# First MoE products in float32 from the un-normalised x, and the scan's last sums in its own layout

**Profile.** The page is one execution under the profiler, slowest core; times in us unless marked ns, Lnnn a source line. Parts: engine busy times, 40 slices in busy tenths (PEclk is TensorE's granted clock), DMA queues, the critical chain, the costliest instruction groups (busy, mean ns, idle before and its releaser), DMA issues.

```text
span 70.2 us, 1694 instructions; the slowest of 8 cores (69.5 to 70.3 us)
## 1 busy us (share of the span) xinstructions
PE 64.3 (92%) x605; PEld 53.3 (76%) x607; DVE 46.2 (66%) x90; ACT 51.5 (73%) x112; POOL 58.3 (83%) x67
## 2 busy tenths in 40 slices
PE   4999889869999999999999969999999999999930
PEld 1368458546898999999895229999899999999820
DVE  4118993897969999999996565539553538264720
ACT  3367489888999699999999987995084956574200
POOL 2039995789999999999679999999999999999200
PEclk9999999999999999999999999999999999999999
DMA  0989999999989999999820000000000000000002
GB/s 2 217 142 243 279 343 294 350 340 329 299 305 393 335 361 336 301 319 348 327 104 0 0 0 0 0 9 0 0 0 0 9 0 0 0 0 9 0 0 75
DMA packets 2584, 10.65 MB, mean 152 GB/s; under 512 B 520, under 2 KB 1032, under 8 KB 2320
## 3 DMA queue, kind: packets, MB, share of 16 engines
q1 hardware_dynamic: 2432, 10.52, 47.1%
q10 hardware_dynamic: 144, 0.02, 0.2%
HBM read 10.41 MB, written 0.13 MB: 150 GB/s over the span
## 4 chain that ended last, share of the span: by engine, by line
PE 55%; ACT 29%; DVE 8%; issue 4%; POOL 0%; ACTq 0%; DVEq 0%; POOLq 0%
PE ps L1076 15%; ACT dA L519 8%; PE ps L1110 8%; PE ps L1083 8%; PE ps L855 6%; PE ps L951 4%; PE ps L1100 4%; ACT early L536 3%; PE ps L966 3%; ACT ET L513 2%; DVE ch L664 2%; DVE ch L668 2%; ACT ET L530 2%; ACT early L530 2%; ACT L451 2%
## 5 line engine op out<-in xcount | busy, mean ns | idle before, releaser
L328 POOL TENSOR_TENSOR diagA<-ident,Aneg 128x256 f32<-128x256 f32 x14 | 8.2, 612 | 3.6 <-DVE Aneg L656 3.6
L825 DVE TENSOR_TENSOR softplus<-softplus,ps 128x384 f32<-128x384 f32 x8 | 4.4, 552 | 8.8 <-ACT softplus L619 7.1
L855 PE MATMUL ps<-zeros 128*128 128x512 bf16 x24 | 8.4, 464 | 1.1 <-POOL zeros L309 0.9
L519 ACT ACTIVATE dA<-dt,Aneg 128x127 f32<-128x127 f32 x28 | 8.9, 395 | 0.0
L744 DVE TENSOR_TENSOR_SCAN X<-dA,ps 128x512 f32<-128x512 f32 x7 | 8.5, 1216 | 0.5 <-PE ps L966 0.5
L619 ACT ACTIVATE softplus<-ps 128x384 f32<-128x384 f32 x8 | 3.8, 491 | 6.6 <-PE ps L1083 6.5
L370 POOL TENSOR_TENSOR ET<-ET,duT 128x512 f32<-128x512 f32 x6 | 7.6, 1275 | 0.1
L387 POOL TENSOR_TENSOR early<-wgu,early 128x384 f16<-128x384 f32 x8 | 7.2, 916 | 0.0
L966 PEld LDWEIGHTS ps<-Bh,ET 128*128 128x128 f32 x56 | 6.9, 192 | 0.2 <-issue 0.2
L1076 PE MATMUL ps<-xhi,early 128*128 128x128 f16 x96 | 6.7, 219 | 0.3 <-ACT xhi L609 0.3
L966 PE MATMUL ps<-Bh,ET 128*128 128x1 f32 x56 | 6.9, 244 | 0.0
(11 more groups left out here) (158 smaller groups left out, 165.0 us busy)
## 6 DMA issues: line engine op xcount, KB each, us to landing
wgu<-w_gu SPq DMA_DIRECT2D x8, 768.0 KB, 17.6
wd<-w_dn SPq DMA_DIRECT2D x2, 1536.0 KB, 19.5
pk<-first SPq DMA_DIRECT2D x1, 257.5 KB, 3.1
xzs<-xz SPq DMA_DIRECT2D x1, 256.0 KB, 4.5
pk<-later SPq DMA_DIRECT2D x1, 193.0 KB, 5.1
xrs<-xr SPq DMA_DIRECT2D x1, 128.0 KB, 15.7
out<-softplus SPq DMA_DIRECT2D x1, 128.0 KB, 1.9
ident<-eye SPq DMA_DIRECT2D x1, 64.0 KB, 3.0
```

The costliest lines, as they stand in the source:

```text
L328: nc.gpsimd.tensor_tensor(diagA[:, h, i:i + PAIR, :], ident[:, :].unsqueeze(1).to_broadcast([P, PAIR, P]), Aneg[:, h * NS + PAIR * s:h * N ...
L519: ins = nc.scalar.activation(dA[:, n - PAIR, h, 1:], dt[:, h, T + 1:], ACT.Exp, scale=Aneg[:, h * NS + n:h * NS + n + 1])
L855: ins = mm(ps[:, bank, :], zeros[:, :].to_broadcast([P, P]), zeros[:, :].to_broadcast([P, 512]), start=True, stop=True, skip_group_check=True)
```

**Old kernel.**

| what | value |
|---|---|
| median of 3 runs | 72.16 us (72.14 to 72.31) |
| the profiled execution: time, span of its slowest core | 72.08 us, 70.3 us |
| TensorE busy / ScalarE / VectorE / GpSimd, of the span | 92% / 73% / 66% / 83% |
| granted TensorE clock | 0.997 to 1.0 on every core |
| in the chain that ended last: TensorE / ScalarE / VectorE | 55% / 29% / 8% |
| first product of gate 0 starts / last down product ends | 41.91 us / 67.41 us |
| GpSimd busy from 44 to 62 us | 18.0 us of 18 |
| VectorE busy from 44 to 62 us | 9.6 us of 18 |

**Computes.**

```python
def mamba(ctx, z):                       # z = layernorm(x), 4 x 256 x 256; inner width 256, 16 states
    x = silu(causal_conv4(ctx @ in_proj.T) + conv_b)
    dt_low, B, C = split(x @ x_proj.T, [8, 16, 16])
    dt = softplus(dt_low @ dt_proj.T + dt_b)
    state = state * exp(dt * A) + (dt * x) * B      # along time
    y = sum_over_states(state * C) + D * x
    return y * silu(z)

def moe(x):                              # 32 experts, 96 units each, top 8
    w = softmax of the top 8 of x @ gate.T, zero elsewhere
    g, u = x @ w_gate, x @ w_up          # per expert
    return (silu(g) * u * w) @ w_down

x = x + tanh(g_xattn) * mamba(ctx, layernorm(x))
x = x + tanh(g_ffn) * moe(layernorm(x))
```

**Modification.** Gate and up of chunk 0 and gate of chunk 1 are computed in float32 from the un-normalised x with a column of ones behind it, which gives the sum of each weight row. The mean times that sum is taken off behind the product, on VectorE, and the reciprocal root is multiplied in: into gate 0 and gate 1, and, for up 0, into the router's weights. The logits come from x with a centred router matrix, made by TensorE during the scan. To have x with channels on partitions, the last two pairs of states are summed in the scan's layout (`YT`), and the rest of the sum is copied and turned in. x is transposed once for the statistics, and its normalised form is transposed back for the other chunks. Chunks 0 and 1 of down are split like the others. The splits of ScalarE and GpSimd are reordered, most of the products of zeros behind the scan's fifth step fall away, and `states(1)` stands ahead of `both_exponents(3)`. The host transposes the x that is added.

```diff
             full_decay(1, 0)
+            full_decay(1, 1)
             act.wait_ge(tail_psum, 1)
             for h in range(H):
                 nc.scalar.activation(tail[:, h, :], ptail[:, h * T:(h + 1) * T], ACT.Identity,
                                      bias=dt[:, h, T:T + 1]).then_inc(tail_ready, 1)
-            full_decay(1, 1)
             cut(1)
             act.wait_ge(duT_psum, 1)
...
                 act.wait_ge(gu_in[c], 16)
-                if c in (4, 5):
+                if c in (5, 6):
                     act.wait_ge(S_ready, STEPS - 1)
-                elif c >= 6:
-                    act.wait_ge(y_added, STEPS)
+                elif c == 7:
+                    act.wait_ge(y_added, 4)
...
-            split_high_half(0, 0)
-            hist_decay(3)
+            split_high_half(1, 1)
             own_decay(4)
             own_decay(5)
-            split_high_half(0, 1)
+            hist_decay(3)
+            split_high_half(2, 0)
             hist_decay(4)
             own_decay(6)
             own_decay(7)
-            split_high_half(1, 0)
+            split_high_half(2, 1)
             hist_decay(5)
             own_decay(8)
             own_decay(9)
-            split_high_half(1, 1)
+            split_high_half(3, 0)
             hist_decay(6)
             own_decay(10)
             own_decay(11)
...
             nc.scalar.activation(ez[:, :, :], ez[:, :, :], ACT.Exp, scale=-1.0).then_inc(z_sigmoid, 1)
...
-            split_high_half(2, 0)
-            split_high_half(2, 1)
-            act.wait_ge(tg_ready, 1)
-            act.wait_ge(szT_psum, 1)
-            nc.scalar.activation(szT[:, :], pszT, ACT.Identity, scale=tg[:, 0:1]).then_inc(szT_ready, 1)
-            split_high(3)
+            split_high_down(0)
+            act.wait_ge(y_added, STEPS - 2)
+            nc.scalar.activation(Yt[:, :], Y, ACT.Copy).then_inc(Y_kept, 1)
+            split_high_half(3, 1)
+            act.wait_ge(gate_centred, 1)
+            nc.scalar.activation(gate_c[:, :], pgate_c, ACT.Copy).then_inc(gate_kept, 1)
+            split_high_down(1)
             split_high(4)
 
             act.wait_ge(x_mean, 1)
             nc.scalar.activation(lv2[:, :], mv2[:, 1:2], ACT.Ln, bias=eps[:, 0:1]).then_inc(x_log, 1)
             act.wait_ge(x_log, 1)
             nc.scalar.activation(rs2[:, :], lv2[:, :], ACT.Exp, scale=-0.5).then_inc(x_rstd, 1)
-            split_high_down(WHOLE)
-
+            split_high_down(2)
+            act.wait_ge(nmx_ready, 1)
+            act.wait_ge(lg_kept, 1)
+            act.wait_ge(x_rstd, 1)
+            nc.scalar.activation(ex[:, :], lg[:, :], ACT.Exp, scale=rs2[:, 0:1], bias=nmx[:, 0:1]).then_inc(ex_ready, 1)
+
+            def weight_sums(c, w):
+
+                act.wait_ge(up_ready if w else g_ready, c + 1)
+                sums = ps[:, w * SUMS + c, 0:CM * WIDE].rearrange("p (i t) -> p i t", i=CM)[:, :, T]
+                nc.scalar.activation(wsum[:, 2 * c + w, :], sums, ACT.Copy, scale=-1.0).then_inc(wsum_kept, 1)
+
+            act.wait_ge(row_psum, 1)
+            nc.scalar.activation(row[:, :, :].rearrange("p a t -> p (a t)"), prow, ACT.Copy).then_inc(row_kept, 1)
+            weight_sums(0, 0)
+            weight_sums(0, 1)
             act.wait_ge(xnT_psum, 1)
             nc.scalar.activation(xhi[:, 0, :], pxT(0), ACT.Copy).then_inc(xhi0_ready, 1)
-            nc.scalar.activation(xnT[:, 0, :], pxT(0), ACT.Copy).then_inc(xnT_kept, 1)
-            split_high(5)
-            act.wait_ge(nmx_ready, 1)
-            nc.scalar.activation(ex[:, :], lg[:, :], ACT.Exp, bias=nmx[:, 0:1]).then_inc(ex_ready, 1)
+            weight_sums(1, 0)
+            act.wait_ge(xn_ready, 1)
+            nc.scalar.activation(x2[:, :], xp, ACT.Copy).then_inc(x2_kept, 1)
+            nc.scalar.preload_act_table_set("silu_and_others")
 
             def silu(c):
                 act.wait_ge(g_ready, c + 1)
-                if c >= 2:
+                if c < 2:
+                    act.wait_ge(g_scaled, c + 1)
+                else:
                     act.wait_ge(h_done, c - 1)
-                nc.scalar.activation(sg[:, c % 2, :], G(c), ACT.Silu).then_inc(silu_done, 1)
+                nc.scalar.activation(sg[:, c % 2, :].rearrange("p (i t) -> p i t", i=CM), blocks(c, 0),
+                                     ACT.Silu).then_inc(silu_done, 1)
 
             def hidden_high(c):
                 act.wait_ge(h_done, c + 1)
-                if c >= WHOLE + 2:
+                if c >= 2:
                     act.wait_ge(down_done, c - 1)
-                nc.scalar.activation(hT[:, c % 2, 0, :], U(c), ACT.Copy).then_inc(hT_kept, 1)
-
+                nc.scalar.activation(hT[:, c % 2, 0, :].rearrange("p (i t) -> p i t", i=CM), blocks(c, 1), ACT.Copy).then_inc(hT_kept, 1)
+
+            split_high(5)
             silu(0)
+            split_high_down(3)
+            hidden_high(0)
             silu(1)
-            act.wait_ge(xn_ready, 1)
-            nc.scalar.activation(x2[:, :], xp, ACT.Copy).then_inc(x2_kept, 1)
+            silu(2)
+            hidden_high(1)
             split_high(6)
-            silu(2)
             silu(3)
+            split_high_down(4)
             hidden_high(2)
-            split_high_down(3)
-            split_high_down(4)
             silu(4)
+            split_high(7)
             hidden_high(3)
-            split_high(7)
             silu(5)
+            split_high_down(5)
             hidden_high(4)
-            split_high_down(5)
+            split_high_down(6)
             silu(6)
             hidden_high(5)
-            split_high_down(6)
             split_high_down(7)
...
+            def last_product(h):
+
+                dve.wait_ge(c_ready, GROUPS)
+                dve.wait_ge(scanned, STEPS - 1)
+                tile = X[:, LATE - PAIR:LATE, h, :]
+                nc.vector.tensor_tensor(tile, tile, crows[:, GROUP - PAIR:GROUP, :], ALU.mult).then_inc(prod_done, 1)
 
             full_drive(0)
...
-                    for k in range(PAIR):
-                        product(s, k, 1)
-
-            dve.wait_ge(y_added, STEPS)
-            dve.wait_ge(szT_ready, 1)
-            nc.vector.tensor_tensor(yz, Y, szT[:, :], ALU.mult).then_inc(yz_ready, 1)
-            dve.wait_ge(yz_ready, 1)
+                    for h in range(H):
+                        last_product(h)
+
+            dve.wait_ge(tg_ready, 1)
+            dve.wait_ge(sz_ready, 1)
             dve.wait_ge(xr_in, 16)
-            nc.vector.tensor_tensor(xp, yz, xrs[:, :], ALU.add).then_inc(xp_ready, 1)
-            dve.wait_ge(xp_ready, 1)
+            for h in range(H):
+                dve.wait_ge(YT_ready, h + 1)
+                nc.vector.scalar_tensor_tensor(YT(h), YT(h), tg[:, 0:1], sz[:, h, :], ALU.mult, ALU.mult).then_inc(yz_ready, 1)
+                dve.wait_ge(yz_ready, h + 1)
+                nc.vector.tensor_tensor(xpT[:, h, 0:T], YT(h), xrs[:, h, :], ALU.add).then_inc(xp_ready, 1)
+            dve.wait_ge(xpT_psum, 1)
             nc.vector.bn_stats(st2[:, :], xp).then_inc(x_stats, 1)
             dve.wait_ge(x_stats, 1)
             nc.vector.bn_aggr(mv2[:, :], st2[:, :]).then_inc(x_mean, 1)
+
+            dve.wait_ge(lg_ready, 1)
+            nc.vector.max(mx8[:, :], LG).then_inc(mx8_ready, 1)
+            nc.vector.tensor_copy(lg[:, :], LG).then_inc(lg_kept, 1)
+            dve.wait_ge(lg_kept, 1)
+            dve.wait_ge(mx8_ready, 1)
+            nc.vector.match_replace(rep[:, :], mx8[:, :], lg[:, :], -3.0e38).then_inc(rep_ready, 1)
+            dve.wait_ge(rep_ready, 1)
+            nc.vector.tensor_tensor(mask, LG, rep[:, :], ALU.not_equal).then_inc(mask_ready, 1)
+
             dve.wait_ge(x_mean, 1)
             dve.wait_ge(x_rstd, 1)
             nc.vector.tensor_scalar(xn[:, :], xp, mv2[:, 0:1], rs2[:, 0:1], ALU.subtract,
                                     ALU.mult).then_inc(xn_ready, 1)
-
-            dve.wait_ge(xnT_psum, 2)
-            nc.vector.tensor_copy(xhi[:, 1, :], pxT(1)).then_inc(xhi1_ready, 1)
-            nc.vector.tensor_copy(xnT[:, 1, :], pxT(1)).then_inc(xnT_kept, 1)
-            dve.wait_ge(xhi1_ready, 1)
-            nc.vector.tensor_tensor(xlo[:, 1, :], pxT(1), xhi[:, 1, :], ALU.subtract).then_inc(xlo_ready, 1)
-            dve.wait_ge(xhi0_ready, 1)
-            dve.wait_ge(xnT_kept, H)
-            nc.vector.tensor_tensor(xlo[:, 0, :], pxT(0), xhi[:, 0, :], ALU.subtract).then_inc(xlo_ready, 1)
-
-            dve.wait_ge(lg_ready, 1)
-            nc.vector.tensor_copy(lg[:, :], LG).then_inc(lg_kept, 1)
-            nc.vector.max(mx8[:, :], LG).then_inc(mx8_ready, 1)
-            dve.wait_ge(mx8_ready, 1)
-            nc.vector.tensor_scalar(nmx[:, :], mx8[:, 0:1], -1.0, None, ALU.mult).then_inc(nmx_ready, 1)
-            dve.wait_ge(lg_kept, 1)
-            nc.vector.match_replace(rep[:, :], mx8[:, :], lg[:, :], -3.0e38).then_inc(rep_ready, 1)
-            dve.wait_ge(rep_ready, 1)
```

(266 more changed lines are left out.)

40 lines of the change are left out of this document (19 added, 21 removed).

**Effect.** The kernel now needs 7.5% more time.

The changed kernel takes 77.33 us (median of 4 runs, 77.23 to 77.53) against 72.15 us for the kernel before on the same chip: a ratio of 1.075, 95% interval 1.072 to 1.077. It is 5.2 us slower. The profiled execution spans 75.8 us on its slowest core. Medians here are over all executions; ratios and their intervals leave out those that count as slow.

What follows compares the result with a forecast made beforehand. TensorE was taken to bound the second half: start 38.1 plus 26.4 us of work gives 64.5, with 3.4 us idle 67.9 against 67.41, so +0.5 us; predicted 72.5 us, range 70.6 to 73.8.

Steps and rivals of the forecast that it cites:

- TensorE's order and the waits decide, and where: At down 0, due at 48 in TensorE's order: low part of hidden 0 ready only at 52.0, 3.4 us idle.
- the clock would hold: TensorE behind the wait at down 0: 3.4 us of idle counted, no term given for a slower clock.
- some risk from the fillers taken out: Products of zeros removed from TensorE's stream: named as a risk beside the +0.5 us, given no size.
- the float32 stream starts at 38.1 us: Behind the scan's last sums: 38.5 after VectorE's sum and add, less 0.4 for the states moved forward.
- the work is 26.4 us: TensorE's stream: 3 x 1.35 + 13 x 1.0 + 8 x 0.98 + 1.5 of transposes, logits, router.
- The way to the other side: First two chunks: ScalarE and VectorE quicker than added up, stall 1 us, time 70.2 us; faster by over 0.3% had 0.36.
- GpSimd starts chunk 6 late: GpSimd's splits: busy throughout, it starts chunk 6 late because its high half is behind silu 2; no size given.

**Why the prediction was right in its direction and wrong in its size.**

Forecast was 72.5 us, range 70.6 to 73.8, and slower as the likeliest side, at 0.52. Measured was 77.33 us, slower by 5.2 us and far outside the range. The forecast difference was 0.35 us, so its direction hung on a small sum of large terms. The end of TensorE's products was forecast at 67.9 us and came at 73.08. Of these 5.18 us the clock is 2.88, the later start of the products 1.67, their work 0.54 and the idle time 0.09.

**Main cause.** TensorE, which bounds the second half of the kernel, came to down 0 (the down product of chunk 0) in its program order before the float16 low part of hidden 0 (the multiplied gates of chunk 0) existed. It stood idle for 3.49 us in all between 48.26 and 53.76 us, 2.32 of them in one piece for that low part, and its clock fell to 0.50 there, which cost 2.9 us more until 60.1 us on the slowest core. With the centring and scaling of gate 1 moved ahead of chunk 0's multiplications, and silu 1 moved forward, 72.67 us were measured in place of 77.33; the wait for the low part was 0.2 us and the clock stayed up. With down of chunks 0 and 1 in float32, which needs no low part, the clock stayed up too and the time was 73.39 us. With products of zeros in the waits, which leave the wait but hold the clock at 1.00, it was 74.84 us.

**The balance.** The last product ends at 73.08 us instead of 67.41, 5.67 us later. The stream of products starts 2.14 us earlier (39.77 against 41.91). Its work is 1.44 us longer (33.31 in all, less 3.49 idle and 2.88 of lost clock, is 26.94; before it was 25.50). Idle time adds 3.49 us and the clock 2.88 us: -2.14 + 1.44 + 3.49 + 2.88 = 5.67.

**That TensorE's order and the waits decide, and where: right.** The forecast named the chain that starts with silu 0 behind the copy, the table load and the split of chunk 5, passes through two multiplications, centring, scaling, silu 1 and two more multiplications, and ends in the low part of hidden 0. It counted 3.4 us of idle time, all in one wait at down 0; 3.49 us were measured, in three waits: 0.58 for silu 0 ahead of gate 3, 0.59 for the high part of hidden 0 and 2.32 for its low part. It had silu 0 end at 47.3; it ended at 48.8. That is mostly the later start of the whole stream, below, and because both sides of the wait moved by about as much, the idle time came out as forecast in spite of it. It gave the chain behind silu 0 4.7 us and it took 4.9 (48.79 to 53.71).

**That the clock would hold: the step that failed.** The forecast counted the idle time at its own length and gave the clock no term, only "some risk from the fillers taken out". Removing products of zeros at the end of the scan and in the norm did no harm by itself: the clock was 1.00 until 51 us on every core of the profiled execution. The risk lay in the wait that the forecast itself had computed. In the kernel before, the gaps between the scan and gate 0 held mostly products of zeros (TensorE busy for 2.95 of the 3.70 us from 38.2 to 41.9), and there was no gap behind them. A forecast idle time of 3 us with nothing in it needed a second price, for products at half clock behind it: the clock kept its level on only 6 of the 32 cores of the four executions, and those spanned 72.0 to 72.4 us against 75.2 to 75.8 for the slowest. The Trainium skill ("TensorE: Matmul & The Clock Gate", Part 1) says that the default state is throttled and that activity releases the throttle; by that rule a long empty wait costs more than its length, and the trace agrees: 1.92 us for nine products that take 0.98 at full clock. With this term, 72.5 + 2.9 = 75.4 us would have been forecast, and what then remains is the later start and the longer work of the next two steps.

**That the float32 stream starts at 38.1 us: too early by 1.67 us.** Three terms were off; it started at 39.77. First, the forecast took 0.4 us off the end of the scan, because the first scan had waited 0.55 us for the states. The first scan did start 0.76 us earlier, but a later one waited 0.24 us and the sixth 0.38 us for ScalarE's decays, and the last one started 0.19 us later than before. Second, the last sums were left where they had been, at 38.18; those of the first half alone end at 38.80, 0.62 us later. Ahead of them TensorE has the products that centre the router's matrix and the second last pair of states to do. With the centring a step earlier and ten products of zeros left out, a core whose clock held started the stream 0.54 us sooner, with VectorE's last products now the ones waited for; a core whose clock fell at the end of the scan started it 0.42 us later. Third, from these sums to the first float32 product the forecast allowed 0.32 us for VectorE's two instructions (38.18 to 38.5). They take 0.37 and 0.30 us, and with the hand-overs between the engines it is 0.97 us (38.80 to 39.77), 0.65 more. 0.40 + 0.62 + 0.65 = 1.67.

**That the work is 26.4 us: nearly right.** It is 26.94 us. Gate or up of one chunk in float32 was taken at 1.35 us; eighteen matmul records took 2.09 us, which is 1.39 us for the twelve of one such product.

**The way to the other side, a stall of 1 us and 70.2 us:** it did not come. With the stall cut to 1.4 us by the other order, the time was 72.67 us, still 0.9% (0.7 to 1.2) above the kernel before. From 45.1 to 53.3 us VectorE is then busy for 7.81 us of 8.20 and ScalarE for 7.69, and the two waits of 0.6 us are for ScalarE, so both engines beside TensorE are nearly full there. So even without the clock's part the change does not pay, in the orders that were tried: it starts 2.1 us earlier, and hands 1.4 us back in longer products and 1.4 us in waits.

**That GpSimd starts chunk 6 late: true, but it does not set the end.** GpSimd stood idle 3.8 us for high parts in the changed kernel, and no wait of TensorE was put down to it.

**What to carry to other kernels.**

When work is moved to run sooner on the bounding engine, follow the first result all the way to its first consumer in that engine's program order; here silu, centring, scaling and multiplications on two other engines took 4.9 us while TensorE had about 2 us to do. Then price a predicted gap of TensorE of the length seen here (2.3 us) twice, once as a wait and once as products at half clock behind it, or fill it; gaps of 0.6 us cost only their length in these runs. And before a change is judged by its time, try the order of instructions on the engines beside the bottleneck: 4.7 of the 5.2 us lost here lay in the place of three calls.

**What the runs showed of the hardware.**

- A single idle stretch of 2.3 us, behind one of 0.6 and one of 0.6 us, preceded the fall of the clock to 0.50. It stayed there, with TensorE busy, until about 60 us on the slowest core, and only until shortly before 57 us on core 1, whose span was 1.5 us shorter. On core 2 it was still 1.00 when the products resumed at 53.75 us and fell about 1 us later. On 6 of the 32 cores of the four executions it did not fall. So the cost of one and the same gap differs by core and run.
- The clock also fell with no idle time at all: on core 0, with the router's centring moved and ten products of zeros gone, TensorE was busy through every microsecond from 30 to 38 us, mostly with products of one column, transposes and float32 products of 32 columns, and from 36 us on the clock was 0.57 and then 0.50. On core 3 it fell too, at about 34.7 us, was back at 1.00 by 39 us, and then stayed there through the same 2.32 us of idle time at down 0. On the other six cores of that execution it held through the scan.
- The table load on ScalarE cost 1.28 us, and the next activation started 0.01 us behind it (45.63 + 1.28, then 46.92). The Trainium skill ("ScalarE: Activation LUTs", What ACT_TABLE_LOAD costs) gives about 1.28 us for the load, which agrees, and about as much again for a drain, 2.66 us in all; here the measurement decides, and no drain shows.
